# Front of a per-row expert kernel: the loads regrouped, the down corrections taken a round at a time, row 0 merged in halves

## What was changed

Round 0 of the up factors comes in two loads, the second with the other half of the columns; each up product of that round becomes two of 256 columns. Round 0 of the down factors, wi and the first two rows of x come in one load of 704 KB, which takes the place of three. The down products are made a whole round at a time, chunk by chunk over four experts, and each round waits for all the copies of its round and for its load. Row 0 is merged in two halves, and its first two products wait for the first half alone. TensorE reads its first expert numbers between the rows instead of ahead of the products, the warm-up has one 512-column product less, and several waits of TensorE in the body are left out (from row 16 on VectorE waits for the relu in TensorE's place).

```diff
-WARM_UP = (512,) * 6 + (256,)
+WARM_UP = (512,) * 5 + (256,)
...
-            for r in range(ROUNDS):
-                sp.dma_start(upf_sb[:, r, :], up_factors[r, :, :]).then_inc(upf_in[r], 16)
-            for r in range(ROUNDS):
-                sp.dma_start(downf_sb[:, r, :], down_factors[r, :, :]).then_inc(downf_in[r], 16)
-            sp.dma_start(wi_sb[:, :], wi_t).then_inc(wi_in, 16)
-            sp.dma_start(xt_sb[:, 0:FIRST, :], xt_0).then_inc(xt_in[0], 16)
+            sp.dma_start(upf_sb[:, 0, 0:D + HALF], up_0).then_inc(upf_in[0], 16)
+            sp.dma_start(upf_sb[:, 0, D + HALF:D + F], up_1).then_inc(upf_in[1], 16)
+            sp.dma_start(upf_sb[:, 1, :], up_2).then_inc(upf_in[2], 16)
+            sp.dma_start(next_sb[:, :], down_wi_rows).then_inc(next_in, 16)
+            sp.dma_start(down1_sb[:, :], down_1).then_inc(down1_in, 16)
             sp.dma_start(wo_sb[:, :, :], wo_t).then_inc(wo_in, 16)
...
             def copy_w2(e):
-                act.wait_ge(w2_product[e], 1)
+                act.wait_ge(w2_product[e // TILES], e % TILES + 1)
...
+                for cols in (slice(0, HALF), slice(HALF, F)) if j == 0 else (slice(0, F),):
+                    merge = dve.scalar_tensor_tensor(
...
+                    if j == 0:
+                        merge.wait_op(w1_copied[1], TILES, "sem-ge")
+                    elif j >= SLOT_SEEN:
+                        merge.wait_op(hidden_made, j - SLOTS + 1, "sem-ge")
...
-            pe.wait_ge(ids_in, 16)
-            experts = [load_expert(j) for j in range(PE_LOADED_FIRST)]
-            for r in range(ROUNDS):
-                pe.wait_ge(upf_in[r], 16)
+            for load, r, begin, end in ((0, 0, 0, HALF), (1, 0, HALF, F), (2, 1, 0, F)):
+                pe.wait_ge(upf_in[load], 16)
...
+            def w2_products(r):
+                for c in range(CH):
+                    for i in range(TILES):
...
             def up(j):
-                pe.wait_ge(row_w1_made, j + 1)
+                pe.wait_ge(row_w1_made, j + 2 if j else 1)
...
-            pe.wait_ge(downf_in[0], 16)
-            pe.wait_ge(w1_by_act, 1)
-            pe.wait_ge(w1_by_dve, 1)
-            w2_products((0, 0), (1, 0))
-            pe.wait_ge(w1_by_act, 2)
-            w2_products((0, 1), (1, 1), (2, 0))
...
-            w2_products((6, 3), (5, 1), (7, 1))
-            w2_products((5, 2), (7, 2))
-            w2_products((5, 3), (7, 3))
-            pe.wait_ge(xt_in[0], 16)
+            pe.wait_ge(next_in, 16)
+            pe.wait_ge(w1_copied[0], TILES)
+            w2_products(0)
+            pe.wait_ge(down1_in, 16)
+            pe.wait_ge(w1_copied[1], TILES)
+            w2_products(1)
...
             for n in range(OUT_PAIRS):
                 up(EARLY + n)
                 if n == 0:
                     pe.wait_ge(w2_merged, E)
-                if n >= TILES:
-                    pe.wait_ge(out_made, n - TILES + 1)
-                down(2 * n, low_ps[n % TILES][:, 0:D])
+                seen = EARLY + n - SLOTS + 1
+                down(2 * n, low_ps[n % TILES][:, 0:D], seen)
```

More of the change, by code:

```diff
@@ L12 @@
 OUT_PAIRS = B // 2
-WARM_UP = (512,) * 6 + (256,)
+WARM_UP = (512,) * 5 + (256,)
 FIRST = 2
 EARLY = 16
+SLOT_SEEN = EARLY
 LOADED_AHEAD = 4
-PE_LOADED_AHEAD, PE_LOADED_FIRST = 12, 2
+PE_LOADED_AHEAD, PE_LOADED_FROM = 12, 2
 COPY_BEHIND = (1, 3, 5, 7)
@@ L20, with build @@
 HALF = F // 2
+NEXT = (F + D) + F + FIRST * S
 FIRST_COPIES, LAST_COPY = (0, 3, 1), 2
 COPIES_BEFORE_UP = (1, 3, 4)
-def build(nc, xt_0, xt_1, xt_2, x_0, x_1, ids, wi_t, up_factors, down_factors, wo_t, out):
+def build(nc, xt_1, xt_2, x_0, x_1, ids, up_0, up_1, up_2, down_wi_rows, down_1, wo_t, out):
     F32, I32 = mybir.dt.float32, mybir.dt.int32
@@ L41, in build, with downf, xt @@
         ids_sb = sb("ids_sb", [1, B], I32)
-        xt_sb = sb("xt_sb", [128, B, S])
+        xt_rest = sb("xt_rest", [128, B - FIRST, S])
         x_sb = sb("x_sb", [128, B, D])
-        wi_sb = sb("wi_sb", [128, F])
         wo_sb = sb("wo_sb", [128, CH, D])
         upf_sb = sb("upf_sb", [128, ROUNDS, D + F])
-        downf_sb = sb("downf_sb", [128, ROUNDS, F + D])
+        next_sb = sb("next_sb", [128, NEXT])
+        wi_sb = next_sb[:, F + D:F + D + F]
+        xt_first = next_sb[:, F + D + F:NEXT].rearrange("p (j t) -> p j t", j=FIRST)
+        down1_sb = sb("down1_sb", [128, F + D])
+        def downf(r):
+            return down1_sb[:, :] if r else next_sb[:, 0:F + D]
+        def xt(j):
+            return xt_first[:, j, :] if j < FIRST else xt_rest[:, j - FIRST, :]
         w1 = sb("w1", [128, E, F])
@@ L60, in build @@
         wi_ps = bank("wi_ps")
[L62 to L65, removed]
+        ids_in, next_in, wo_in, down1_in = sem("ids_in"), sem("next_in"), sem("wo_in"), sem("down1_in")
+        upf_in = [sem(f"upf_in{k}") for k in range(3)]
+        xt_in = [sem(f"xt_in{k}") for k in range(2)]
         x_in = [sem(f"x_in{k}") for k in range(2)]
-        w1_product, w2_product = sem("w1_product"), [sem(f"w2_product{e}") for e in range(E)]
+        w1_product, w2_product = sem("w1_product"), [sem(f"w2_product{r}") for r in range(ROUNDS)]
         up_product, down_product = sem("up_product"), sem("down_product")
-        w1_by_act, w1_by_dve = sem("w1_by_act"), sem("w1_by_dve")
+        w1_copied, half_copied = [sem(f"w1_copied{r}") for r in range(ROUNDS)], sem("half_copied")
         row_w1_made, hidden_made = sem("row_w1_made"), sem("hidden_made")
@@ L85, in _ @@
         def _(sp):
-            for r in range(ROUNDS):
-                sp.dma_start(upf_sb[:, r, :], up_factors[r, :, :]).then_inc(upf_in[r], 16)
-            for r in range(ROUNDS):
-                sp.dma_start(downf_sb[:, r, :], down_factors[r, :, :]).then_inc(downf_in[r], 16)
-            sp.dma_start(wi_sb[:, :], wi_t).then_inc(wi_in, 16)
-            sp.dma_start(xt_sb[:, 0:FIRST, :], xt_0).then_inc(xt_in[0], 16)
+            sp.dma_start(upf_sb[:, 0, 0:D + HALF], up_0).then_inc(upf_in[0], 16)
[3 more added lines that the diff above has]
+            sp.dma_start(down1_sb[:, :], down_1).then_inc(down1_in, 16)
             sp.dma_start(wo_sb[:, :, :], wo_t).then_inc(wo_in, 16)
-            sp.dma_start(xt_sb[:, FIRST:EARLY, :], xt_1).then_inc(xt_in[1], 16)
-            sp.dma_start(xt_sb[:, EARLY:B, :], xt_2).then_inc(xt_in[2], 16)
+            sp.dma_start(xt_rest[:, 0:EARLY - FIRST, :], xt_1).then_inc(xt_in[0], 16)
+            sp.dma_start(xt_rest[:, EARLY - FIRST:, :], xt_2).then_inc(xt_in[1], 16)
             sp.dma_start(x_sb[:, 0:EARLY, :], x_0).then_inc(x_in[0], 16)
@@ L112, in _ @@
             pool.wait_ge(wo_in, 16)
-            pool.wait_ge(row_w1_made, FROM_PSUM)
+            pool.wait_ge(row_w1_made, FROM_PSUM + 1)
             for n, e in enumerate((*FIRST_COPIES, LAST_COPY, *range(TILES, E))):
@@ L124, in _ @@
                 act.wait_ge(w1_product, e + 1)
-                act.activation(w1[:, e, :], table_bank(e)[:, :], ACT.Copy).then_inc(w1_by_act, 1)
-            act.wait_ge(w1_by_dve, 3)
-            act.activation(w1[:, 7, HALF:F], table_bank(7)[:, HALF:F], ACT.Copy).then_inc(w1_by_act, 1)
+                act.activation(w1[:, e, :], table_bank(e)[:, :], ACT.Copy).then_inc(w1_copied[e // TILES], 1)
+            act.wait_ge(half_copied, 1)
+            act.activation(w1[:, 7, HALF:F], table_bank(7)[:, HALF:F], ACT.Copy)\
+                .then_inc(w1_copied[1], 1)
             def copy_w2(e):
-                act.wait_ge(w2_product[e], 1)
+                act.wait_ge(w2_product[e // TILES], e % TILES + 1)
                 act.activation(w2_raw[:, e, :], table_bank(e)[:, :], ACT.Copy, scale=ALPHA).then_inc(w2_copied, 1)
@@ L140, in _ @@
                 copy_w2(e)
-            act.wait_ge(wi_in, 16)
+            act.wait_ge(next_in, 16)
             act.wait_ge(w2_copied, 1 + FIRST_COPIES.index(TILES - 1))
-            act.activation(wi_ps[:, :], wi_sb[:, :], ACT.Copy).then_inc(wi_copied, 1)
+            act.activation(wi_ps[:, :], wi_sb, ACT.Copy).then_inc(wi_copied, 1)
             copy_w2(LAST_COPY)
@@ L154, in load_expert, with copy_w1 @@
                 return dve.value_load(ids_sb[0:1, j:j + 1], min_val=0, max_val=E - 1)
-            def copy_w1(e, columns=F):
+            def copy_w1(e, columns, copied):
                 dve.wait_ge(w1_product, e + 1)
-                dve.tensor_copy(w1[:, e, 0:columns], table_bank(e)[:, 0:columns]).then_inc(w1_by_dve, 1)
+                dve.tensor_copy(w1[:, e, 0:columns], table_bank(e)[:, 0:columns]).then_inc(copied, 1)
             def make_row_w1(j):
@@ L162, in make_row_w1 @@
                     dve.wait_ge(wi_copied, 1)
[L163 to L167, removed]
+                for cols in (slice(0, HALF), slice(HALF, F)) if j == 0 else (slice(0, F),):
+                    merge = dve.scalar_tensor_tensor(
+                        out=row_w1[:, j % SLOTS, cols],
+                        in0=w1[:, bass.ds(experts[j], 1), cols].rearrange("p e f -> p (e f)"), scalar=ALPHA,
```

(90 more changed lines are left out.)

## What the kernel has to compute

```python
# x [32, 128, 128], wi [512, 128], wo [128, 512], ranks 16 and 16, ALPHA = 2
h  = einsum('bsd,fd->bsf', x, wi)
h += ALPHA * einsum('bsr,fr->bsf', einsum('bsd,rd->bsr', x, common_wi_a), common_wi_b)
h += expert_lora(x, expert_ids, experts_wi_a, experts_wi_b)      # ALPHA, gathered by row
h  = relu(h)
o  = einsum('bsf,df->bsd', h, wo)
o += ALPHA * einsum('bsr,dr->bsd', einsum('bsf,rf->bsr', h, common_wo_a), common_wo_b)
o += expert_lora(h, expert_ids, experts_wo_a, experts_wo_b)
return x + o
```

## Baseline

| what | value |
|---|---|
| time of the profiled execution | 71.29 us |
| its span | 69.3 us |
| median of three runs | 71.63 us |
| TensorE matmul busy | 66.2 us, 95% of the span |
| VectorE, ScalarE, GpSimd busy | 43%, 39%, 15% |
| chain of waits that ended last | PE 95%, of it 41% the up products (L245) and 40% plus 2% the down products (L253) |
| granted clock, mean of the run | 1.0 |

### Profiler output for the unedited kernel

The page is one execution under the profiler, slowest core; times in us unless marked ns, Lnnn a source line. Parts: engine busy times, 40 slices in busy tenths (PEclk is TensorE's granted clock), DMA queues, the critical chain, the costliest instruction groups (busy, mean ns, idle before and its releaser), DMA issues.

```text
span 69.3 us, 1784 instructions
## 1 busy us (share of the span) xinstructions
PE 66.2 (95%) x599; PEld 62.0 (89%) x599; DVE 30.0 (43%) x53; ACT 26.7 (39%) x47; POOL 10.1 (15%) x12
## 2 busy tenths in 40 slices
PE   5999999999999999999999999999999999999960
PEld 2243999999999999999999999999999999999950
DVE  0006898776877735054053252351450450520230
ACT  2406998888866650230330330320311302303300
POOL 1000007999990000000000000000000000000000
PEclk9999999999999999999999999999999999999999
DMA  0999999999100000220220201202202202202111
GB/s 0 284 304 341 428 434 421 430 425 383 43 0 0 0 9 0 76 76 0 82 74 5 76 24 52 80 5 76 76 0 76 80 5 76 77 4 76 56 57 38
DMA packets 4041, 8.23 MB, mean 119 GB/s; under 512 B 450, under 2 KB 2754, under 8 KB 3650
## 3 DMA queue, kind: packets, MB, share of 16 engines
q1 hardware_dynamic: 4032, 8.13, 31.5%
q10 hardware_dynamic: 2, 0.00, 0.0%
HBM read 6.03 MB, written 2.10 MB: 117 GB/s over the span
## 4 chain that ended last, share of the span: by engine, by line
PE 95%; DVE 0%; issue 0%
PE up_ps L245 41%; PE low_ps L253 40%; PE low_ps L213 4%; PE up_ps L225 3%; PE low_ps L233 2%; PE up_ps L233 2%; PE up_ps L253 2%; PE low_ps L225 1%; DVE out_sb L203 0%; PE wi_ps L233 0%; PE wi_ps L225 0%
## 5 line engine op out<-in xcount | busy, mean ns | idle before, releaser
L136 ACT ACTIVATE hidden<-up_ps 128x512 f32<-128x512 f32 x32 | 19.2, 599 | 34.4 <-PE up_ps L245 34.4
L245 PE MATMUL up_ps<-xt_sb,row_w 128*128 128x128 f32 x256 | 31.3, 275 | 0.0
L253 PE MATMUL low_ps<-w,hidden 128*128 x248 | 30.3, 275 | 0.0
L245 PEld LDWEIGHTS up_ps<-xt_sb,row_w 128*128 128x128 f32 x256 | 29.9, 192 | 0.1
L253 PEld LDWEIGHTS low_ps<-w,hidden 128*128 128x128 f32 x248 | 29.0, 192 | 0.0
L165 DVE SCALAR_TENSOR_TENSOR row_w<-w,wi_ps 128x512 f32<-128x512 f32 x29 | 19.8, 683 | 3.2 <-PE up_ps L245 2.9
L175 DVE TENSOR_TENSOR out_sb<-low_ps,x_sb 128x256 f32<-128x256 f32 x15 | 6.4, 425 | 25.8 <-PE low_ps L253 25.8
L116 POOL TENSOR_TENSOR w<-w_raw,wo_sb 128x512 f32<-128x512 f32 x8 | 9.9, 1284 | 10.3 <-ACT w_raw L132 10.3
L213 PE MATMUL low_ps<-const-bfloat16-1.0 128*128 128x512 bf16 (+1 forms) x7 | 2.9, 594 | 0.8 <-PEq L335 0.8
L158 DVE COPY w<-up_ps 128x512 f32<-128x512 f32 x1 | 0.7, 692 | 5.9 <-PE wi_ps L225 5.9
L213 PEld LDWEIGHTS low_ps<-const-bfloat16-1.0 128*128 128x128 bf16 x7 | 0.9, 135 | 2.1 <-issue 2.1
(11 more groups left out here) (20 smaller groups left out, 13.5 us busy)
## 6 DMA issues: line engine op xcount, KB each, us to landing
x_sb<-x SPq DMA_DIRECT2D x2, 1024.0 KB, 12.6
out<-out_sb SPq DMA_DIRECT2D x15, 128.0 KB, 1.7
xt_sb<-xt SPq DMA_DIRECT2D x1, 1024.0 KB, 8.9
xt_sb<-xt SPq DMA_DIRECT2D x1, 896.0 KB, 6.9
upf_sb<-up_factors SPq DMA_DIRECT2D x2, 320.0 KB, 3.1
downf_sb<-down_factors SPq DMA_DIRECT2D x2, 320.0 KB, 4.7
wi_sb<-wi_t SPq DMA_DIRECT2D x1, 256.0 KB, 5.2
wo_sb<-wo_t SPq DMA_DIRECT2D x1, 256.0 KB, 5.2
```

Of the source, the lines that this page charges most:

```text
L136: act.activation(hidden[:, j, :, :].rearrange("p c t -> p (c t)"), up_ps[j % SLOTS][:, :], ACT.Relu).then_inc(hidden_made, 1)
L245: product = pe.matmul(up_ps[j % SLOTS][:, c * S:(c + 1) * S], row_w1[:, j % SLOTS, c * 128:(c + 1) * 128], xt_sb[:, j, :], start=True, sto ...
L253: product = pe.matmul(into, hidden[:, j, c, :], w2[:, bass.ds(experts[j], 1), c, :].rearrange("p e d -> p (e d)"), start=(c == 0), stop=(c ...
```

## Measured

The kernel now needs 2.3% more time.

The changed kernel takes 72.78 us (median of six runs, 72.36 to 74.09) where the kernel before takes 71.18 us (median of six, 70.97 to 71.86). The ratio is 1.0227, with a 95% interval of 1.0179 to 1.0276: slower by some 1.6 us, where 71.0 us was forecast. The profiled execution took 72.75 us, with a span of 71.0 us; the one before had 69.3 us.

What follows compares the result with a forecast made beforehand. TensorE was taken to bound the kernel without gaps from the body's start, every row costing the same, so time moves with that start. A body starting near 8.85 instead of 9.44, 0.6 us earlier, gave 71.0 us, between 70.5 and 71.7.

Steps and rivals of the forecast that it cites:

- a body that starts 0.6 us earlier: End of the front: row 0's first half merged by 8.4, first down copy by 8.6, body starting near 8.85 us.
- Round 0 starts near 3.3 us: First up products: first load 192 instead of 320 KB and one warm-up product less, each some 0.43 us; start before 3.75.
- The up tables are done 0.3 us earlier: End of the up rounds: 0.3 us earlier rather than 0.45; last up-table copy ends near 7.85 instead of 8.19 us.
- Round 1 runs partly at the slow pace: Second round of up products: part of it still runs at round 0's slower pace, so 0.3 us gained, not 0.45.
- A whole round of down products takes 0.85 us: Down products: four groups at about 0.21 us each, 0.85 us a round; round 1 runs from 8.0 to 8.85.
- The 704 KB load lands at 6.6 to 7.2 us: Load for down round 0: at 300 to 430 GB/s it lands near 6.6 to 7.2; that round is done by about 8.0.
- An earlier front is worth as much at the end: Whole kernel: every row costs the same work after the change, so the time moves with the body's start, 0.6 us earlier.
- The waits left out in the body bring nothing: TensorE's body: no gain given for the waits left out, because no idle time stands before those products.
- The strongest way to slower, 72.3 us, was the 704 KB load: Front: load lands 1.3 us later, body starts near 10.1, time 72.3 us; chance of slower by over 1% was 0.11.

Runs made afterwards that it cites:

- the kernel with the long warm-up: The changed kernel with only the warm-up of the kernel before, six products of 512 columns instead of five: 71.89, 73.34, 73.45 and 71.89 us, no interval.

## Looking back

### Why the prediction was wrong

The prediction was 71.0 us, counted from 71.63 us, and a body that starts 0.6 us earlier; measured were 72.78 us (1.0227 times the kernel before, 1.0179 to 1.0276) and a body that starts 1.60 us later, at 11.04 instead of 9.44 us.

The main cause is the split of round 0's up factors into two small loads. The load behind them, round 1's up factors, then lands late: TensorE could start on it at 5.96 us in the changed kernel, and at 5.79, 6.03, 6.21 and 6.76 us in four other kernels with the split, one of them the kernel before with the split alone. In the three kernels without it, round 1 never waited beyond the end of round 0 and was started at 5.14 to 5.61 us. With the split alone put into the kernel before, the time was 1.0101 times that of the kernel before (1.0016 to 1.0186, from two executions). With only the 704 KB load taken apart and the split kept it was 71.93 us, 1.0133 times (1.0064 to 1.0201). With all front loads and the warm-up put back as they were and the rest of the change kept, it was 71.39 us, 1.0039 times (1.0013 to 1.0064). These runs show that the split delays round 1 and costs time.

The 704 KB load is a second loss. With the split and the short warm-up undone and this load kept, four of ten executions gave a ratio of 0.9975 (0.9926 to 1.0024), but the other six took 72.01 to 72.43 us, and the traced one of the six waited 2.20 us for it. How the 1.6 us divide between the two loads is not shown.

Point by point:

- *Round 0 starts near 3.3 us.* Right: 3.21.
- *The up tables are done 0.3 us earlier.* This step failed. The forecast took the rate of the old loads, about 300 GB/s, for the new ones, and gave no time to the arrival of round 1's factors, since they had been there in time before. The DMA moved the two small loads at 348 to 405 GB/s and then fell to between 26 and 236 GB/s from 2.9 to 4.7 us. Round 1 ended at 8.05 (5.96 plus 2.09) instead of 6.79 us: 1.26 us later.
- *Round 1 runs partly at the slow pace.* Mis-sized: all of it did, 2.09 us for eight records against 1.14 at the quick pace, and the first down round too (1.74 us from 7.83 to 9.57, against 0.99). The pages' granted clock reads full in all slices of both kernels and hides this; the durations show it. Warm-up products of 512 columns start 0.43 us apart, 1.2 columns a nanosecond, which is the 1.2 GHz level, and the quick products take half as long, which fits 2.4 GHz. The Trainium skill, "TensorE: Matmul & The Clock Gate", Part 1, names these two levels, and the durations agree. With the gap between the up rounds filled by products of ones, and round 1's factors still as late (5.79), the body started at 9.59 instead of 11.04 us and the ratio was 1.0111 (1.0040 to 1.0182).
- *A whole round of down products takes 0.85 us.* Mis-sized: 0.99 and 1.00 us from round to round at the quick pace, so two rounds take 0.3 us more, half of the forecast gain. The row that it was worked out from says so: 1.22 us for five groups is 0.24 us a group and not 0.21, and 0.98 us a round.
- *The 704 KB load lands at 6.6 to 7.2 us.* This step failed too: TensorE started on it at 7.60 and 7.93 us in two traces where it stood waiting, and at 8.36 in a third. Two rounds of 1.00 us behind it put the body at 9.59, 9.93 and 10.36 us, all later than 9.44, so the forecast gain was out of reach in these traces even at the quick pace. In the changed kernel itself TensorE was busy until then, so it set nothing.
- *An earlier front is worth as much at the end.* Not shown: with the old loads the body started 0.35 us earlier and its last add came only 0.13 us earlier, as the body took 57.84 instead of 57.62 us; the runs show no gain. Round 1 had also started 0.31 us earlier there, with the same loads, as the pace rose earlier. ScalarE's first relu, on which later rows wait, started at 10.58 us there and at 10.63 before; that ScalarE is what holds the body back is likely and was not tried.
- *The waits left out in the body bring nothing.* Right: the body took 57.62 us in both kernels.
- *The strongest way to slower, 72.3 us, was the 704 KB load.* The price came near by chance: in the changed kernel's trace a load of 320 KB in third place was late, and the 704 KB load ended no wait of the chain.

What stays open: how much of the 1.6 us is pace over many executions. The changed kernel and the one with only the 704 KB load taken apart give TensorE the same products up to the end of round 0, but in the profiled executions the pace rose near 10 us in the one and near 4 us in the other. In the latter and in the kernel with the long warm-up it then stayed quick through gaps of 1.46 and 1.04 us. In the kernel before with the split alone TensorE was quick too, stood still for 2.00 us, and the granted clock read 0.50, the 1.2 GHz level, from 7 to 10 us. So the moment at which the pace rises differs between executions; a gap need not lower the pace, and can be followed by a fall. The same section of the Trainium skill says that the number of slow products at a kernel's start varies from run to run; these traces agree, with a rise between about 4 and 10 us. A mean granted clock of 0.976 or less stands in 5 of the 25 executions of kernels with the split, and in none of 63 without it (0.998 or more), so such falls went with the split; that the gap is the reason is not shown.

### What to carry to other kernels

A load that is made smaller to come sooner has to be judged with the load behind it: look at the rate of the DMA in fine slices over the stretch where the next load is due, and at which wait ends last there, before a gain at the first product is counted. A front that starts earlier but then waits for a load has gained nothing, and where TensorE is still at its slow pace such a gap can come together with more slow products (here 2.09 us for a round instead of 1.14). When several small front loads are merged, the first reader waits for the last byte of all of them: here until 7.6 to 8.3 us, where the forecast had 7.2 at most.

### What the runs showed of the hardware

- Small loads were not slow in themselves. Rows of 1,536 and 1,024 bytes a partition moved at 348 to 405 GB/s; the Trainium skill, "DMA: Bandwidth & Descriptors", Specifications, gives 512 bytes as the least for full rate, and the trace agrees. The dip, to between 26 and 236 GB/s for 1.8 us, came in the load behind them. The kernel before has a shorter one too, 77 to 205 GB/s from 4.8 to 5.4 us, also behind its first two loads. With round 0 in one load and the 704 KB load third, the rate never fell below 231 GB/s from 2.6 to 6 us. So it is not known whether the small size of the two loads or only their number makes the next one slow; neither was tried alone.
- TensorE's pace rose at different times in executions whose warm-up began at 0.77 or 0.78 us: near 4 us in the kernel with only the 704 KB load taken apart, near 5.6 in the kernel before, and near 10 in the changed one, where it had stood still for 0.66 us. After a standstill of 2.00 us, with the split alone in the kernel before, the granted clock fell to 0.50 and was full again from 10.4 us.
